# Approximate steps: from a negated-identity product on the matrix engine to a fused write by the vector engine into PSUM

## The edit

The sum of neighbouring places of the path no longer goes to SBUF. VectorE computes `after * -1 - before` in two fused operations, one for each head, and writes it into the PSUM bank of the rests. The matmul with the negated identity is gone, and the exact products, whose sign is as before, add to what lies in the bank (`start=False` on all of them). Since the bank is now written by VectorE, VectorE waits until ScalarE has copied out the rests of the pattern before, where it used to wait for the rests of two patterns ago to be formed. At the start TensorE opens the two banks once with a matmul each.

```diff
--- before.py
+++ after.py
@@ -723,21 +723,19 @@
         self.w = st.sb("w", [P, 3, C, H0 + 2])
         self.sgn = st.sb("sgn", [P, 1])
         self.signed = st.sb("signed", [P, P])
-        self.minus = st.sb("minus", [P, P])
         self.floor = st.sb("floor", [P, 1])
         self.y = st.sb("y", [P, 2, D])
         self.z = st.sb("zc", [P, 2, NG, H0])
         spare = k.S[:].rearrange("p a f -> p (a f)")
         self.x_mask = spare.rearrange("p (c t) -> p c t", c=C)
-        self.d = spare[:, 0:4 * D].rearrange("p (j h f) -> p j h f", j=2, h=2)
-        self.track = spare[:, 4 * D:4 * D + 2 * ROW].rearrange("p (h f) -> p h f", h=2)
+        self.track = spare[:, 0:2 * ROW].rearrange("p (h f) -> p h f", h=2)
         self.path = st.sb("path", [P, 2, 1 + D])
         self.first, self.second = (arena[:, 4 * n * ROW:4 * (n + 1) * ROW].rearrange("p (j h f) -> p j h f", j=2, h=2) for n in range(2))
-        (self.w_in, self.x_split, self.diag_ready, self.diag_used, self.p_ready, self.p_copied, self.path_ready,
+        (self.w_in, self.x_split, self.rests_open, self.diag_ready, self.diag_used, self.p_ready, self.p_copied, self.path_ready,
          self.path_copied, self.step_ready, self.rest_ready, self.rest_copied, self.chain_done, self.z_ready) = st.sems(
-            "chain_w_in", "x_split", "diag_ready", "diag_used", "products_ready", "products_copied", "path_ready",
+            "chain_w_in", "x_split", "rests_open", "diag_ready", "diag_used", "products_ready", "products_copied", "path_ready",
             "path_copied", "steps_ready", "rests_ready", "rests_copied", "chain_done", "z_ready")
-        st.start_at_one(self.diag_used, self.diag_used, self.rest_ready, self.rest_ready, self.rest_copied, self.chain_done, self.chain_done, self.path_ready, self.path_copied, self.p_copied)
+        st.start_at_one(self.diag_used, self.diag_used, self.rest_copied, self.chain_done, self.chain_done, self.path_ready, self.path_copied, self.p_copied)
         self.a_bank = k.ps[:, 4:6, :].rearrange("p b (c h q) -> p (b c) h q", c=2, h=2)
         self.b_bank = k.ps[:, 6:8, :].rearrange("p b (c h q) -> p (b c) h q", c=2, h=2)
 
@@ -747,7 +745,6 @@
         dve.memset(self.w[:, 0, :, H0:], 0.0)
         dve.memset(self.floor[:], FLOOR)
         dve.tensor_scalar(self.x_mask.bitcast(U32), k.XT[:].bitcast(U32), SPLIT, None, ALU.bitwise_and)
-        dve.tensor_scalar(self.minus[:], k.ident[:], -1.0, None, ALU.mult)
         dve.drain()
         dve.tensor_copy(self.xh[:], self.x_mask)
         dve.tensor_tensor(self.xl[:], k.XT[:], self.x_mask, ALU.subtract)
@@ -758,6 +755,7 @@
         halves(dve, self.w[:, 0], self.w[:, 1], self.w[:, 2])
         dve.tensor_scalar(self.signed[:], k.ident[:], self.sgn[:, 0:1], None, ALU.mult)
         dve.drain().then_inc(self.x_split, 1)
+        dve.wait_ge(self.rests_open, 1)
 
     def diagonals(self, pool, q, j):
 
@@ -766,6 +764,12 @@
         for n, d in ((1, self.dh), (2, self.dl)):
             last = pool.tensor_tensor(d[:, j], fan(self.signed[:], full, 1, 1), fan(self.w[:, n, :, ds(2 * q, 2)], full, 3), ALU.mult)
         last.then_inc(self.diag_ready, 1)
+
+    def open_rests(self, pe):
+
+        for b in (6, 7):
+            last = pe.matmul(self.k.ps[:, b, :], self.k.ident[:], self.k.XT[:, 0, 0:L], start=True, stop=True)
+        last.then_inc(self.rests_open, 1)
 
     def products(self, pe, i, p):
 
@@ -784,15 +788,10 @@
 
         m, j, t = i * PAIRS + p, p // TT, p % TT
         pe.wait_ge(self.step_ready, m + 1)
-        pe.wait_ge(self.rest_copied, m + 1)
-        for half in range(2):
-            pe.matmul(self.b_bank[:, 2 * half:2 * half + 2], self.minus[:],
-                      self.d[:, p % 2, :, half * 2 * P:(half + 1) * 2 * P].rearrange("p h (c q) -> p c h q", c=2), start=True, stop=False,
-                      skip_group_check=True)
         for c in range(C):
             x = slice(t * P, (t + 1) * P)
             for n, (a, b) in enumerate(((self.xh, self.dh), (self.xl, self.dh), (self.xh, self.dl), (self.xl, self.dl))):
-                last = pe.matmul(self.b_bank[:, c], a[:, c, x], b[:, j, c], start=False, stop=(n == 3), skip_group_check=True)
+                last = pe.matmul(self.b_bank[:, c], a[:, c, x], b[:, j, c], start=False, stop=(c == C - 1 and n == 3), skip_group_check=True)
         last.then_inc(self.rest_ready, 1)
         if t == TT - 1:
             pe.drain().then_inc(self.diag_used, 1)
@@ -807,7 +806,7 @@
     def copy_rests(self, act, i, p):
 
         m = i * PAIRS + p
-        act.wait_ge(self.rest_ready, m + 3)
+        act.wait_ge(self.rest_ready, m + 1)
         act.wait_ge(self.chain_done, m + 1)
         rest = self.b_bank.rearrange("p c h (i n) -> p h c i n", n=2)
         for n, to in enumerate((self.first[:, p % 2, :, 0:ROW:3], self.second[:, p % 2, :, 1:ROW:3])):
@@ -835,8 +834,11 @@
                                           ALU.subtract, ALU.subtract)
         last.then_inc(self.path_ready, 1)
         dve.drain()
-        dve.wait_ge(self.rest_ready, m + 1)
-        dve.tensor_tensor(self.d[:, p % 2], self.path[:, :, 1:], self.path[:, :, 0:D], ALU.add).then_inc(self.step_ready, 1)
+        dve.wait_ge(self.rest_copied, m + 1)
+        for h in range(2):
+            after, before = (self.path[:, h, n:n + D].rearrange("p (c q) -> p c q", c=C) for n in (1, 0))
+            last = dve.scalar_tensor_tensor(self.b_bank[:, :, h, :], after, -1.0, before, ALU.mult, ALU.subtract)
+        last.then_inc(self.step_ready, 1)
 
     def chain(self, dve, i, p):
 
@@ -1061,6 +1063,7 @@
 
             @block.tensor
             def _(pe):
+                chain.open_rests(pe)
                 pe.wait_ge(chain.x_split, 1)
                 with pe.Fori(0, KV0) as i:
                     order(lambda p: chain.products(pe, i, p), lambda p: chain.rests(pe, i, p), lambda u: ahead.product(k, pe, i, u))
```

## The computation

```python
q = (hidden_states @ Wq.T).reshape(B, L, H, D)      # B, L, H, D = 2, 512, 32, 128
dt = jax.nn.softplus(hidden_states @ Win.T + dt_bias)
A = -jnp.exp(A_log_bias)
g = dt * A                                           # exponents of the decay
```

## The kernel as it stood

| | |
|---|---|
| time, median of 2 runs | 4265.32 us (4263.04 to 4267.6) |
| the profiled execution, its own time | 4277.44 us |
| its span | 4275.7 us |
| TensorE matmul busy | 3632.3 us, 85% of the span |
| VectorE busy | 2505.6 us, 59% |
| ScalarE busy | 1410.3 us, 33% |
| GpSimd busy | 1043.7 us, 24% |

### One profiled run, no edit

The page is one execution under the profiler, slowest core; times in us unless marked ns, Lnnn a source line. Parts: engine busy times, 40 slices in busy tenths (PEclk is TensorE's granted clock), DMA queues, the critical chain, the costliest instruction groups (busy, mean ns, idle before and its releaser), DMA issues. The chain is left out here.

```text
span 4275.7 us, 45704 instructions
## 1 busy us (share of the span) xinstructions
PE 3632.3 (85%) x14418; PEld 2100.4 (49%) x14418; DVE 2505.6 (59%) x3421; ACT 1410.3 (33%) x2742; POOL 1043.7 (24%) x668
## 2 busy tenths in 40 slices
PE   0799999999999992599996888867986988888887
PEld 0466565666656561355554454533433434555553
DVE  7688797888879887577773444442002001455552
ACT  0356455554645551233331111111100101344441
POOL 0547374563736540323220100000000000000000
PEclk9999999999999996799997999987998999766768
DMA  0111111111111010333320110100110110000001
GB/s 20 59 57 58 38 60 36 64 43 42 63 36 60 36 62 10 126 142 129 140 96 18 74 38 36 49 14 5 44 47 10 34 37 30 1 0 0 0 0 39
DMA packets 59214, 197.86 MB, mean 46 GB/s; under 512 B 7681, under 2 KB 8322, under 8 KB 47266
## 3 DMA queue, kind: packets, MB, share of 16 engines
q1 hardware_dynamic: 52562, 162.66, 10.2%
q10 hardware_dynamic: 6480, 33.03, 2.1%
HBM read 151.50 MB, written 44.17 MB: 46 GB/s over the span
## 5 line engine op out<-in xcount | busy, mean ns | idle before, releaser
L847 DVE TENSOR_TENSOR_SCAN S<-dt_arena 128x768 f32<-128x768 f32 x256 | 563.0, 2239 | 107.3 <-ACT dt_arena L815 107.1
L834 DVE TENSOR_TENSOR_SCAN dt_path<-dt_y,dt_floor 128x512 f32<-128x512 f32 x256 | 382.7, 1536 | 85.8 <-ACT dt_y L805 83.7
L815 ACT ACTIVATE dt_arena<-ps 128x256 f32<-128x256 f32 x512 | 201.1, 517 | 303.7 <-PE ps L795 303.7
L839 DVE TENSOR_TENSOR S<-dt_path 128x1024 f32<-128x1024 f32 x128 | 237.6, 1856 | 11.8
L1179 PE MATMUL ps<-gla_wo,gla_yT 128*128 128x512 f32 x544 | 240.7, 596 | 0.7 <-ACT gla_yT L1304 0.7
L789 PE MATMUL ps<-S,dt_minus 128*128 128x512 f32 x512 | 240.6, 592 | 0.0
L780 PE MATMUL ps<-dt_dh,dt_xh 128*128 128x256 f32 x512 | 185.6, 363 | 56.7 <-issue 31.3
L654 PE MATMUL ps<-dt_wg,XT 128*128 128x512 f32 x512 | 230.0, 592 | 0.0
L645 PE MATMUL ps<-XT,dt_wq 128*128 128x512 f32 x512 | 230.0, 592 | 0.0
L654 PE MATMUL ps<-dt_we,XT 128*128 128x512 f32 x512 | 230.0, 592 | 0.0
L795 PE MATMUL ps<-dt_dh,dt_xh 128*128 128x256 f32 x512 | 195.8, 382 | 0.0
(11 more groups left out here) (377 smaller groups left out, 7526.7 us busy)
## 6 DMA issues: line engine op xcount, KB each, us to landing
ahead_qk<-dt_ahead SPq DMA_DIRECT2D x80, 256.0 KB, 2.0
gla_qkT<-ahead_qk SPq DMA_DIRECT2D x16, 1280.0 KB, 6.2
ahead_gate<-dt_ahead SPq DMA_DIRECT2D x64, 256.0 KB, 2.2
gla_dec<-gla_g_dram SPq DMA_DIRECT2D x16, 1024.0 KB, 8.3
gla_sg<-ahead_gate SPq DMA_DIRECT2D x16, 1024.0 KB, 10.6
pair_w<-in_a_wqkv SPq DMA_DIRECT2D x8, 1536.0 KB, 6.3
dt_wq<-in_a_wq ACTq DMA_DIRECT2D x9, 1024.0 KB, 5.3
dt_wg<-in_a_wg ACTq DMA_DIRECT2D x9, 1024.0 KB, 4.8
```

Source lines behind the costliest of these rows:

```text
L815: last = act.activation(to[:, h].rearrange("p (c i) -> p c i", c=C), rest[:, h, :, :, n], ACT.Copy, scale=-1.0)
L834: last = dve.tensor_tensor_scan(self.path[:, h, 1:], self.y[:, h, :], self.floor[:, 0:1].to_broadcast([P, D]), 0.0, ALU.subtract, ALU.subt ...
L839: dve.tensor_tensor(self.d[:, p % 2], self.path[:, :, 1:], self.path[:, :, 0:D], ALU.add).then_inc(self.step_ready, 1)
L847: dve.tensor_tensor_scan(self.track[:, h, :], self.first[:, p % 2, h], self.second[:, p % 2, h], 0.0, ALU.add, ALU.subtract)
```

## Expected

The prediction took the matrix engine to bound the step-size stage, with VectorE next, capping the gain at 130 to 155 us. Expecting some not to come, it took 105 us: 4265 - 105 = 4160 us, between 4100 and 4222.

## Timing with the edit

Run time went down by 2.8%.

| | before | after |
|---|---|---|
| time, median of 2 runs | 4265.32 us | 4145.1 us (4142.94 to 4147.27) |
| ratio, 95% interval | | 0.9724 (0.97 to 0.9747) |
| span of the profiled execution | 4275.7 us | 4141.2 us |
| TensorE matmul busy | 3632.3 us | 3439.5 us |
| VectorE busy | 2505.6 us | 2536.4 us |

What follows compares the result with a forecast made beforehand.

Steps and rivals of the forecast that it cites:

- TensorE bounds the stage: Step-size stage, one pattern repeated 128 times: matrix engine busy 295 and 290 us of two 300 us stretches, 11.5 us a pattern.
- 241 us of matrix work: Step-size stage: products with the negated identity, 1.88 us in each of 128 patterns, nearly all on the path.
- VectorE is the next limit: Step-size stage: without 94 and 69 us of waits VectorE needs 10.1 us a pattern, 10.3 to 10.5 with two fused operations.
- the cap: Step-size stage: VectorE's own time limits the gain to 1.0 to 1.2 us per pattern, 130 to 155 us in all.
- Two fused writes cost 0.2 to 0.4 us more than one sum: VectorE's sum of 1024 elements becomes two fused operations of 512 into PSUM, estimated 0.2 to 0.4 us more.
- Beside GpSimd's rotation the change gives little or costs something: About six patterns of sixteen, while GpSimd rotates queries and keys: VectorE already ran without waits at 12 us a pattern.
- The single bank holds the steps back: Other patterns: one result bank serves writing, adding and copying, so steps wait for the copy of the pattern before; unsized.
- 105 us as the likely gain: Whole kernel: likely gain once some of the 130 to 155 us does not come, 4265 to 4160 us.
- the deduction from the cap: Step-size stage: part of 130 to 155 us lost to rotation patterns, the single bank and projection-job patterns no longer evening out.
- VectorE's mean of 10.1 us: Step-size stage: VectorE's time per pattern without its waits, (1300 - 163) / 113 = 10.1 us.

## Looking back

### Why the prediction was right

The main cause of the measured 120 us: the matmul with the negated identity, 1.88 us in each of 128 patterns, lay on the engine that bounded the stage, and about half of its 241 us came as a gain before VectorE became the limit. Shown by putting equal matrix work back into the changed kernel, which then took 4301 us instead of 4145, and by taking the same work out of the old kernel, which then took 4117 us instead of 4265.

- *TensorE bounds the stage, 241 us of matrix work go, and TensorE is left with about 9.6 us a pattern.* This held: it was busy 295 of 300 us before and 279 of 300 us after. With GpSimd's rotation cut to 4 of its 512 columns, TensorE bounds the stage again (293 of 300 us), at 1200 / 124 = 9.7 us a pattern.
- *VectorE is the next limit, at 10.3 to 10.5 us a pattern, which caps the gain at 130 to 155 us.* This held with a small miss. A loop of 16 patterns took 169.24 us after the change (between the same instructions of two loops, at 673.35 and 842.59 us), 10.6 us a pattern, and the stage gained 124 us, just under the cap. VectorE's waits for ScalarE's copies, 161 us in 1300, fell to 24 us. The prediction names these waits wrongly: the 94 us were for the copied rests and the 69 us for the copied products, not for products and approximations. Their sum, on which the cap rests, is right.
- *Two fused writes cost 0.2 to 0.4 us more than one sum.* Measured: 2.14 against 1.86 us, 0.28 us a pattern.
- *Beside GpSimd's rotation the change gives little or costs something.* It costs: in the thick of the rotation a pattern went from 12.0 to 13.1 us, because the pair takes 3.2 us there and the one sum took 2.07. Over one loop the five patterns beside the rotation went from 59.9 to 61.3 us, and the other eleven from 125.3 to 108.0 us. With the rotation cut to 4 of its 512 columns the changed kernel took 4036 us. The Trainium skill, in "SBUF — State Buffer", section "SBUF: two separate sides", says that VectorE and GpSimd share a pair of ports as an exclusive lock, held for a whole instruction, and that a VectorE operation with two inputs in SBUF takes part in it when GpSimd's operation reads SBUF, as the rotation does. The traces agree that the two get in each other's way: the same sum takes 1.22 us beside a quiet GpSimd and 2.07 us beside a busy one.
- *The single bank holds the steps back.* This hardly showed: VectorE waited 15.7 us in 1300 for the bank. With one sum written into the bank the stage ended at 1484.9 us; with the sum kept in SBUF and the product left out of the old kernel, where nothing waits for the bank in this way, it ended at 1483.0 us. The bank does cost with TensorE as the limit: with the matrix work put back these waits were 163 us in 1200 and the kernel came out 36 us slower than the one before.
- *105 us as the likely gain.* 15 us too low. The term at fault is the deduction from the cap. With the measured 0.28 us the cap is (11.5 - 10.34) x 128 = 149 us, so some 44 us were taken off; what did not come of the stage's gain is 25 us, about what VectorE's remaining waits make (24 us in 1300, 0.19 us a pattern). VectorE's mean of 10.1 us already held the patterns beside the rotation at 12 us, so taking off for those again counted part of them twice.

### What to carry to other kernels

When work is taken off the engine that bounds a stage, the gain ends where the next engine's time without its waits begins: (stretch - its waits) / patterns gave 10.1 us here, 10.3 to 10.5 with the new instructions, and 10.6 was measured. The figure is on the low side, because the engine's operations can grow when its waits go: with the product merely left out of the old kernel, VectorE's instructions were the same and a pattern took 1200 / 116 = 10.3 us, not 10.1. Such a mean holds all kinds of patterns already; don't take off for the bad ones again. Beside a busy GpSimd an instruction more cost a turn more: splitting one sum in two cost 0.08 us in quiet patterns and 1.1 us in crowded ones.

### What the runs showed of the hardware that was not expected

- A sum of 1024 elements took VectorE as long into PSUM as into SBUF: 1.82 us on average in the changed kernel with a single sum, 1.85 us in the old kernel without the products, 1.23 us in both where GpSimd is quiet.
- A turn behind GpSimd that one instruction is spared seems to be partly taken by the next: with one operation instead of two the writes became 0.3 us a pattern shorter, and the tiny sum of 128x2 elements, 0.16 us by itself, grew from 0.76 to 0.87 us on average.
